# Linear attention: the state's diagonal copied by ScalarE, silu from tanh, two operations moved from GpSimd to VectorE, the first rotation ahead of v, the last tile regrouped

## The chip, the cores and the metric

The kernel runs on the 8 cores of one Trainium2 chip. The input has 2 batches of 1024 tokens of width 512. Four cores share a batch: each of them computes the whole first layer for its batch's 1024 tokens (in an order of tokens of its own), and the second layer's output for a quarter of them. The cores send nothing to each other. The metric is the time of the slowest core in device microseconds.

## The reference, cut to what matters

Layer 0 is a linear attention beside a routed feed-forward layer (32 experts, 6 for each token), and the two meet in a gated sum. Layer 1 (softmax attention beside a ternary feed-forward layer) follows and is left out here.

```python
# x: (2, 1024, 512); H = 16 heads of DK = 32; CHUNK = 64
xn = _layernorm(x, axis=-1)
q = split(xn @ qw + qb); k = split(xn @ kw + kb); v = split(xn @ vw + vb)
g = jax.nn.sigmoid(split(xn @ gw + gb))
q = jax.nn.elu(apply_rope(q)) + 1.0
k = jax.nn.elu(apply_rope(k)) + 1.0
kv = jnp.einsum('bhncd,bhnce->bhnde', kc, vc)     # per chunk of 64 tokens
scum = jnp.cumsum(kv, axis=2)                     # the state, up to and with the chunk
zcum = jnp.cumsum(kc.sum(axis=3), axis=2)
num = jnp.einsum('bhncd,bhnde->bhnce', qc, scum)
den = jnp.einsum('bhncd,bhnd->bhnc', qc, zcum)[..., None] + 1e-06
s = (gc * (num / den)) @ ow + ob
f = shared(xn) + sum over the 6 experts of gate * expert(xn)
x = x + s * silu(f)
xn = _layernorm(x, axis=-1)                       # layer 1 begins
```

## The kernel before, in words

The program is a row of stages, each an `nc.Block` in which every engine has its own list of instructions in order; the engines meet by semaphores only, and all of them meet between blocks. The stage that is changed is `linear_attention` (L952 on); ahead of it are the experts, behind it `layer_norm` for layer 1 (`ln1`, L83 on) and `project_qkv`.

**Tiles.** `linear_attention` goes over NB = 8 tiles of P = 128 tokens, each with two chunks (h = 0, 1) of 64. A tile's 16 heads stand in DC = 4 column groups `c` of 128 columns, with HG = 4 heads of DK = 32 in each. The state is a running sum in PSUM, banks KV and KV + 1: for each column group one product of 128 key columns with 129 columns (128 of v and one of ones), written by `outer` (L1280). Only the diagonal blocks of 32 by 32, where key and value are of one head, belong to the reference.

**Operations of a tile, by name.** VectorE: `bias_qk` (L1141: q and k out of PSUM, 1024 wide), `cosines` (L1147) and, on GpSimd, `sines` (L1042, two halves), whose sum is `turn` (L1160), the rotation. ScalarE's `exps` (L1089, L1091) and VectorE's `map_qk` (L1165) make elu + 1 of it. `bias_v` (L1154) writes v. `state` (L1173, L1175) multiplies the PSUM sums with a mask of zeros and ones, 512 wide and then 16 wide, and writes S, which `outputs` (L1297) multiplies with the turned queries; `divide` (L1182 to L1188) divides. `turn_outputs` (L1305) transposes the quotient, `gate` (L1197) multiplies it with the sigmoid that waits in `m.x`, `high` (ScalarE, L1103) and `low` (GpSimd, L1047) split it into two float16 parts, and `project_out` (L1314 on, 12 products) and `bias_o` (L1220) give s. `fetch` (GpSimd, L1032) gathers the 6 expert rows of each token by six indirect DMAs, `combine` (VectorE, L1206, six instructions) sums them, `sigmoid` (ScalarE, L1109) and `silu_of` (GpSimd, L1051) make silu, `add_x` (GpSimd, L1056 and L1059) adds s * silu to x, which SyncE has loaded again, and `moments_of` (VectorE, L1212 and L1214) takes the mean and variance for `ln1`. ScalarE also sums the absolute ternary weights, two pieces of 1024 in a tile (`side_sum`, L1097).

**Order.** It is written out by hand. In tile j VectorE does state(j,0), bias_qk(j+1), gate(j-1), cosines(j+1), state(j,1), turn(j+1), bias_v(j+1), divide(j), map_qk(j+1), bias_o(j-1), combine(j), moments_of(j-3). GpSimd does sines(j+1), low(j-1), fetch(j+1), add_x(j-2), silu_of(j-1). ScalarE copies the turned queries (L1117), then high(j-1), exps(j+1), sigmoid(j-1), two side sums. TensorE does project(j+1) for q and k (24 products), turn_q(j), outer(j,0), turn_outputs(j-1), half of v's projection of j+1, outer(j,1), the other half, outputs(j,0), outputs(j,1), project_out(j-1). The waits that tie them: outer(j,1) waits for state(j,0), outputs(j,h) for state(j,h), project_out(j-1) for low(j-1) and for bias_qk(j+1), the k part of project(j+2) for bias_o(j-1) (they share a bank), and bias_qk(j+1) for map_qk(j) and for the projection. After the loop there remain, for tiles 6 and 7, bias_o, low, silu_of, add_x and moments. `ln1` takes the moments of the last LATE_TILES = 2 tiles itself.

Behind each `sigmoid` stands a one-element Exp (L1111), so that the table of Exp is loaded again before `exps` needs it.

Of the kernel before, what the change touches and what calls it, by code (L numbers as in the profile page):

```python
# [32 lines left out]
LATE_TILES = 2  # L33
# [554 lines left out]
def experts(nc, m, tag, blocks, further):  # L588
# [4 lines left out]
    with ctx:  # L593
# [40 lines left out]
        def _(sp):  # L634
# [319 lines left out]
def linear_attention(nc, m):  # L954
# [3 lines left out]
    with ctx:  # L958
        sb = lambda name, shape, dt=F32: ctx.enter_context(nc.sbuf_tensor("la_" + name, shape, dt))
        W = P + 1  # L960
        SW = P + HG
# [4 lines left out]
        ahead = sb("ahead", [P, NB])  # L966
# [4 lines left out]
        rows, cos, sin, mask = m.la_rows, m.la_cos, m.la_sin, m.la_mask  # L971
# [3 lines left out]
        v = sb("v", [P, 2, DC, W])  # L975
        qT = sb("qT", [P, DC, P])
        S = sb("S", [P, 2, DC, SW])
# [3 lines left out]
        parts = sb("parts", [P, 2 * K, D])  # L981
        silu = sb("silu", [P, 2, D])
# [5 lines left out]
        ones_set = m.sem("la_ones")  # L988
        part_loaded = [m.sem(f"la_part_loaded{i}") for i in range(2)]
        added = m.sem("la_added")  # L990
        sig_done, silu_done = m.sem("la_sig_done"), m.sem("la_silu_done")
# [13 lines left out]
        LOADS = 4 + 2 + 1  # L1005
# [20 lines left out]
        def _(pool):  # L1026
# [18 lines left out]
            def low(j):  # L1045
                pool.wait_ge(ao_hi, j + 1)
                pool.tensor_tensor(aol[:, j % 2], ag[:, :, :], aoh[:, j % 2], ALU.subtract).then_inc(ao_lo, 1)  # L1047

            def silu_of(j):
                pool.wait_ge(sig_done, j + 1)  # L1050
                pool.tensor_tensor(silu[:, j % 2, :], silu[:, j % 2, :], m.acc[:, j, :], ALU.mult).then_inc(silu_done, 1)  # L1051

# [8 lines left out]
            pool.memset(v[:, :, :, P:W], 1.0).then_inc(ones_set, 1)  # L1061
# [6 lines left out]
            for j in range(NB):  # L1068
                if j and j + 1 < NB:
                    sines(j + 1)  # L1070
                if j:
                    low(j - 1)
# [4 lines left out]
                if j:  # L1077
                    silu_of(j - 1)
            low(NB - 1)
            silu_of(NB - 1)  # L1080
            add_x(NB - 2)
            add_x(NB - 1)

        @block.scalar
        def _(act):
# [1171 lines left out]
```

## Time and profile before

| | |
|---|---|
| median of 3 runs | 713.42 us (709.47, 713.42, 724.31) |
| the profiled execution | 693.23 us, its slowest core's span 691.3 us (core 3) |
| spans of the 8 cores | 679.8 to 691.3 us, granted clock 0.926 to 0.940 |
| busy over the whole span | TensorE 83%, VectorE 71%, ScalarE 50%, GpSimd 46% |
| `linear_attention` on core 3 | first VectorE instruction at 322.5 us, last GpSimd instruction ends at 483.0 us |
| next stage's first instruction | 487.2 us |

The span runs from the first to the last instruction of a core. The profiled execution is taken on its own, so its stage times are read against 693.2 us and not against the median. The page's chain of waits goes back only through the last stage, so the stage of linear attention has to be read from its own stretch: busy time by stretch, and the order in time of each engine.

### The profile page before, as it was taken

The numbers are of one execution on the slowest core, as the hardware profiler recorded it, in microseconds if no ns is written. First come the engines' busy times: TensorE is split into PE (matmuls) and PEld (weight loads), VectorE is DVE, ScalarE is ACT, GpSimd is POOL, SyncE is SP. The second block draws the span as 40 slices with busy tenths as digits, with TensorE's granted clock in tenths as the row PEclk, the third lists the DMA queues.
The fourth block names the chain that finished last, engine by engine and source line by source line (L and its number), as shares of the span: only waits on it lengthen the run. The fifth ranks groups of instructions, "written<-read, shape, count | busy, mean of one in ns | idle before, by whom it ended". The sixth has DMA issues, their size and how long they took to land. (4 is left out here: it accounts for less than half of the span.)

```text
span 691.3 us, 11628 instructions; the slowest of 8 cores (679.8 to 691.3 us)
## 1 busy us (share of the span) xinstructions
PE 576.4 (83%) x4477; PEld 360.6 (52%) x4477; DVE 488.1 (71%) x734; ACT 347.6 (50%) x464; POOL 317.1 (46%) x249
## 2 busy tenths in 40 slices
PE   0499979999999899997989889863477678879996
PEld 0376635777757677773545445441334455534443
DVE  5589972789976877873499788875688556778413
ACT  1443333789675877762145444482543412245772
POOL 0335273333333233101778999994379777500000
PEclk9879989999999999998999999977578779999999
DMA  8497055799999999993355555550690330020000
GB/s 245 143 257 257 1 134 156 198 302 315 316 293 319 287 322 328 318 230 127 92 170 176 160 165 167 168 167 16 197 354 21 135 90 3 0 64 2 4 2 31
DMA packets 44061, 116.38 MB, mean 168 GB/s; under 512 B 7779, under 2 KB 8675, under 8 KB 39520
## 3 DMA queue, kind: packets, MB, share of 16 engines
q1 hardware_dynamic: 35040, 89.90, 41.5%
q0 software_dynamic: 8960, 25.67, 13.2%
q8 instruction: 38, 0.62, 0.4%
q14 instruction: 23, 0.19, 0.1%
HBM read 99.30 MB, written 19.43 MB: 172 GB/s over the span
## 5 line engine op out<-in xcount | busy, mean ns | idle before, releaser
L692 POOL DMA_INDIRECT ex_xg<-rows_scratch,m_tokens x64 | 72.0, 1125 | 130.5 <-PE bank L843 110.0
L782 DVE SCALAR_TENSOR_TENSOR ex_wl<-m_ex_stage,ex_wh 128x2048 f16<-128x2048 f32 x32 | 73.7, 2303 | 21.5 <-ACT ex_wh L713 14.3
L65 PE MATMUL bank<-ex_xT,ex_wh 128*128 128x256 f16 x256 | 69.8, 272 | 1.4 <-DVE ex_wl L782 1.4
L1767 DVE TENSOR_REDUCE m_mx<-bank 128x1 f32<-128x512 f32 (+2 forms) x96 | 49.2, 552 | 29.6 <-PE bank L1879 16.5
L67 PE MATMUL bank<-ex_xT,ex_wl 128*128 128x256 f16 x256 | 69.8, 273 | 0.0
L66 PE MATMUL bank<-ex_xT,ex_wh 128*128 128x256 f16 x256 | 69.8, 273 | 0.0
L1032 POOL DMA_INDIRECT la_parts<-y_scratch,m_slots x48 | 64.1, 1336 | 12.0 <-issue 11.1
L713 ACT ACTIVATE ex_wh<-m_ex_stage 128x2048 f16<-128x2048 f32 x32 | 60.9, 1902 | 4.1 <-PEq L242 4.1
L1742 ACT ACTIVATE m_stage<-bank 128x1024 f32<-128x1024 f32 (+3 forms) x64 | 41.0, 650 | 19.4 <-PE bank L1899 11.7
L65 PE MATMUL bank<-ex_wh,ex_hh 128*128 128x512 f16 x128 | 48.5, 379 | 0.0
L66 PE MATMUL bank<-ex_wl,ex_hh 128*128 128x512 f16 x128 | 48.5, 379 | 0.0
L67 PE MATMUL bank<-ex_wh,ex_hl 128*128 128x512 f16 x128 | 48.5, 379 | 0.0
L739 ACT ACTIVATE ex_y<-bank 128x512 f32<-128x512 f32 x32 | 19.0, 595 | 46.4 <-DMA y_scratch<-ex_y 21.9
L65 PE MATMUL bank<-m_la_parts,m_xhl 128*128 128x512 f16 x96 | 37.9, 395 | 5.0 <-issue 5.0
L843 PE MATMUL bank<-m_ident,ex_xg 128*128 128x128 f16 x512 | 34.0, 219 | 4.9 <-DMA ex_xg<-rows_scratch,m_tokens 3.0
L1206 DVE SCALAR_TENSOR_TENSOR m_acc<-la_parts,m_gates,m_acc 128x512 f32<-128x512 f32 x48 | 37.0, 771 | 1.4
L843 PEld LDWEIGHTS bank<-m_ident,ex_xg 128*128 128x128 f16 x512 | 31.1, 98 | 13.1 <-issue 3.4
L66 PE MATMUL bank<-m_la_parts,m_xhl 128*128 128x512 f16 x96 | 37.9, 395 | 0.0
L67 PE MATMUL bank<-m_la_parts,m_xhl 128*128 128x512 f16 x96 | 37.7, 393 | 0.0
L233 PE MATMUL bank<-m_ident,ln_xt 128*128 128x128 f16 x128 | 14.6, 300 | 27.7 <-POOL ln_xt L214 25.6
L719 ACT ACTIVATE ex_xT<-bank 128x1024 f16<-128x1024 f16 x32 | 32.5, 1016 | 2.4 <-PE bank L843 2.4
L1877 PE MATMUL bank<-m_ks,m_qs 128*128 128x512 f16 (+2 forms) x96 | 28.0, 344 | 6.4 <-DVE m_mx L1767 6.1
(301 smaller groups left out, 1565.6 us busy)
## 6 DMA issues: line engine op xcount, KB each, us to landing
m_ex_stage<-in_WE SPq DMA_DIRECT2D x34, 1024.0 KB
y_scratch<-ex_y SPq DMA_DIRECT2D x32, 512.0 KB
m_x<-in_x SPq DMA_DIRECT2D x16, 256.0 KB, 4.5
la_side<-in_w1T SPq DMA_DIRECT2D x8, 512.0 KB, 6.7
la_side<-in_w2T SPq DMA_DIRECT2D x8, 512.0 KB, 7.1
m_stage<-in_w1T SPq DMA_DIRECT2D x4, 1024.0 KB, 10.0
m_stage<-in_w2T SPq DMA_DIRECT2D x4, 1024.0 KB, 11.2
rows_scratch<-ln_xt SPq DMA_DIRECT2D x8, 256.0 KB, 2.2
```

Source lines behind the costliest of these rows:

```text
L65: pe.matmul(out, w_hi, x_hi, start=start, stop=False, **kw)
L66: pe.matmul(out, w_hi, x_lo, start=False, stop=False, **kw)
L67: return pe.matmul(out, w_lo, x_hi, start=False, stop=stop, **kw)
L692: pool.indirect_dma_start(xg[:, t % XR, :], None, m.rows_dram, bass.IndirectOffsetOnAxis(ap=m.tokens[:, at:at + 1], axis=0), **bound).then ...
L713: act.activation(wh[:, i % WR, :], stage[:, i % SR, :], ACT.Copy, scale=WS).then_inc(w_hi, 1)
L719: act.activation(*turned_tile(i, 0), ACT.Copy).then_inc(evacuated[0], 1)
L782: dve.scalar_tensor_tensor(wl[:, i % WR, :], stage[:, i % SR, :], WS, wh[:, i % WR, :], ALU.mult, ALU.subtract).then_inc(w_lo, 1)
L843: mm = pe.transpose(to[:, a, c, :], xg[:, t % XR, at:at + P], m.ident16[:, :])
L1032: pool.indirect_dma_start(parts[:, j % 2 * K + k, :], None, m.y_dram, bass.IndirectOffsetOnAxis(ap=m.slots[:, j, k:k + 1], axis=0)).then_i ...
L1206: dve.scalar_tensor_tensor(m.acc[:, j, :], parts[:, j % 2 * K + k, :], m.gates[:, j, k:k + 1], m.acc[:, j, :], ALU.mult, ALU.add).then_inc ...
L1742: act.activation(pexp[:, u % 2, :, 0:n].rearrange("p (s h) n -> p s h n", s=2), m.bank[:, at:at + 2, 0:2 * n].rearrange("p s (h n) -> p s ...
L1767: dve.tensor_reduce(to, m.bank[:, max_bank(u), 0:n], AX.X, ALU.max).then_inc(max_done, 1)
```

## The change

`S` and `v` get a new layout: each head has its own 33 columns, 32 of v and one of ones (HW = DK + 1, W = HG * HW = 132). `S` is set to zero once, by a GpSimd memset of 1056 columns. `state` moves from VectorE to ScalarE and copies only the four diagonal blocks: four Copy instructions on 32 partitions each, 2 x 2 x 33 = 132 wide, for each chunk. The mask and its DMA are gone. `low` and `silu_of` move from GpSimd to VectorE. `sigmoid` becomes `tanh_of`: silu(f) = 0.5 * f * (1 + tanh(f / 2)); VectorE computes (tanh + 1) * f, and the factor 0.5 goes into `bias_o` and, once, into the row of ob. The one-element Exp behind each is gone. In tile 0 `turn` stands ahead of `bias_v`. The last tile's work on VectorE is put in another order, and its `add_x` moves from GpSimd to VectorE, as do the moments of tile 6 (LATE_TILES = 1).

```diff
-LATE_TILES = 2
+LATE_TILES = 1
-        W = P + 1
-        SW = P + HG
+        HW = DK + 1
+        W = HG * HW
-        v = sb("v", [P, 2, DC, W])
+        v = sb("v", [P, 2, DC, HG, HW])
-        S = sb("S", [P, 2, DC, SW])
+        S = sb("S", [P, 2, DC, HG, HW])
...
 gpsimd:
-            pool.memset(v[:, :, :, P:W], 1.0).then_inc(ones_set, 1)
+            pool.memset(v[:, :, :, :, DK:HW], 1.0).then_inc(ones_set, 1)
+            pool.memset(S[:, :, :, :, :], 0.0).then_inc(ones_set, 1)
...
             for j in range(NB):
                 if j and j + 1 < NB:
                     sines(j + 1)
-                if j:
-                    low(j - 1)
                 if j and j + 1 < NB:
                     fetch(j + 1)
                 if j >= 2:
                     add_x(j - 2)
-                if j:
-                    silu_of(j - 1)
-            low(NB - 1)
-            silu_of(NB - 1)
+            pool.drain()
             add_x(NB - 2)
-            add_x(NB - 1)
 scalar:
+            def tanh_of(j):
+                act.wait_ge(added, K * (j + 1))
+                if j >= 2:
+                    act.wait_ge(silu_done, j - 1)
+                act.activation(tanh[:, j % 2, :], m.acc[:, j, :], ACT.Tanh, scale=0.5).then_inc(tanh_done, 1)
+            def state(j, h):
+                act.wait_ge(kv_done, 2 * j + h + 1)
+                if j:
+                    act.wait_ge(num_done, 2 * (j - 1) + h + 1)
+                else:
+                    act.wait_ge(ones_set, 2)
+                for i in range(HG):
+                    rows_of = slice(i * DK, (i + 1) * DK)
+                    ins = act.activation(
+                        S[rows_of, h, :, i, :].rearrange("p (b c) e -> p b c e", b=2),
+                        m.bank[rows_of, KV:KV + 2, 0:2 * W].rearrange("p b (c h e) -> p b c h e", h=HG, e=HW)[:, :, :, i, :],
+                        ACT.Copy)
+                ins.then_inc(state_set, 1)
...
                 act.activation(qT[:, :, :], ...).then_inc(qT_sb, 1)
+                state(j, 0)
                 if j:
                     high(j - 1)
+                state(j, 1)
+                if j:
+                    tanh_of(j - 1)
                 if j + 1 < NB:
                     exps(j + 1)
-                if j:
-                    sigmoid(j - 1)
                 for half in range(2):
                     side_sum(2 * j + half)
 vector:
+            def silu_of(j):
+                dve.wait_ge(tanh_done, j + 1)
+                if j >= 2:
+                    dve.wait_ge(o_gated, j - 1)
+                dve.scalar_tensor_tensor(silu[:, j % 2, :], tanh[:, j % 2, :], 1.0, m.acc[:, j, :], ALU.add,
+                                         ALU.mult).then_inc(silu_done, 1)
...
             cosines(0)
+            dve.tensor_scalar(rows[:, 3, :], rows[:, 3, :], 0.5, None, ALU.mult).then_inc(rows_halved, 1)
+            turn(0)
             bias_v(0)
-            turn(0)
             map_qk(0)
             for j in range(NB):
-                state(j, 0)
-                if j + 1 < NB:
+                last = j + 1 == NB
+                if not last:
                     bias_qk(j + 1)
                 if j:
                     gate(j - 1)
-                if j + 1 < NB:
+                if not last:
                     cosines(j + 1)
-                state(j, 1)
-                if j + 1 < NB:
+                if j:
+                    low(j - 1)
+                if not last:
                     turn(j + 1)
                     bias_v(j + 1)
+                if j:
+                    silu_of(j - 1)
                 divide(j)
...
+            combine(NB - 1, range(0, 2))
+            bias_o(NB - 2)
+            gate(NB - 1)
+            combine(NB - 1, range(2, 3))
+            low(NB - 1)
+            combine(NB - 1, range(3, K))
+            moments_of(NB - 4)
+            silu_of(NB - 1)
+            bias_o(NB - 1)
+            add_x(NB - 1)
+            moments_of(NB - 3)
             dve.wait_ge(side_used, SIDES)
             dve.tensor_reduce(m.magnitude[:, :], sums[:, :, :], AX.X, ALU.add)
-            bias_o(NB - 1)
-            moments_of(NB - 3)
+            moments_of(NB - 2)
```

## Rows read from the trace of the kernel before

**Rows 1.** Busy time by stretch: us, each engine (count), then clock, DMA share, GB/s

```profile
338.20:353.10 14.90, 14.15 (x83) 7.96 (x82) 12.32 (x19) 4.75 (x7) 10.74 (x8) 1.00 0.40 118
...
353.10:369.30 16.20, 15.20 (x79) 8.18 (x80) 14.96 (x22) 8.70 (x12) 12.65 (x9) 0.89 0.51 152
...
404.50:423.50 19.00, 16.82 (x84) 8.87 (x82) 15.94 (x24) 8.82 (x12) 17.39 (x13) 0.91 0.56 173
...
423.50:441.10 17.60, 16.31 (x96) 9.31 (x96) 15.01 (x23) 8.70 (x12) 16.02 (x12) 1.00 0.50 142
...
441.10:459.30 18.20, 11.17 (x63) 6.68 (x61) 15.68 (x24) 8.70 (x12) 16.60 (x13) 0.94 0.55 166
...
459.30:483.00 23.70, 12.09 (x53) 7.30 (x52) 12.26 (x24) 10.14 (x14) 15.32 (x13) 0.72 0.22 80
```

**Rows 2.** VectorE's timeline, tile 4: start, us, instruction, [idle before <-releaser]

```profile
404.60 0.66 DVE L1173 TENSOR_TENSOR la_S<-bank,m_la_parts 128x512 f32<-128x512 f32 x1
...
406.99 1.86 DVE L1147 TENSOR_TENSOR la_t<-la_a,m_la_parts 128x1024 f32<-128x1024 f32 x1
...
411.32 2.09 DVE L1160 TENSOR_TENSOR la_a<-la_t 128x1024 f32<-128x1024 f32 x1 [1.78 <-POOL la_t L1042]
...
417.48 4.68 DVE L1206 SCALAR_TENSOR_TENSOR m_acc<-la_parts,m_gates,m_acc 128x512 f32<-128x512 f32 x6
```

**Rows 3.** GpSimd's timeline, tile 4 and the start of tile 5

```profile
411.18 1.15 POOL L1047 TENSOR_TENSOR la_aol<-la_ag,la_aoh 128x512 f16<-128x512 f32 x1
...
412.48 1.80 POOL L1032 DMA_INDIRECT la_parts<-y_scratch,m_slots  x1
...
422.21 1.27 POOL L1056 TENSOR_TENSOR la_s<-la_s,la_silu 128x512 f32<-128x512 f32 x1
...
424.79 1.28 POOL L1051 TENSOR_TENSOR la_silu<-la_silu,m_acc 128x512 f32<-128x512 f32 x1
...
426.01 3.57 POOL L1042 TENSOR_TENSOR la_t<-la_a,m_la_parts 128x512 f32<-128x512 f32 x2
```

**Rows 4.** TensorE's timeline between the transposes of tiles 2 and 3

```profile
385.44 0.66 PE L1305 MATMUL bank<-m_ident,la_ao 128*128 128x128 f32 x4
...
394.20 0.39 PE L65 MATMUL bank<-m_la_parts,la_aoh 128*128 128x512 f16 x1 [2.77 <-POOL la_aol L1047]
...
403.62 0.66 PE L1305 MATMUL bank<-m_ident,la_ao 128*128 128x128 f32 x4
```

**Rows 5.** Groups of ScalarE instructions by shape; its timeline around a Tanh

```profile
L1109 ACT ACT_TABLE_LOAD x8 | 10.3, 1283 | 0.1
...
L1742 ACT ACTIVATE m_stage<-bank 128x128 f32<-128x128 f32 x8 | 2.2, 277 | 1.9 <-PE bank L1899 1.0
...
618.22 1.15 ACT L1736 ACTIVATE tf_tanh<-m_ffn 128x512 f32<-128x512 f32 x2
```

**Rows 6.** The same operations with the other engine at rest: timelines, one group

```profile
343.91 1.30 DVE L1160 TENSOR_TENSOR la_a<-la_t 128x1024 f32<-128x1024 f32 x1 [1.80 <-POOL la_t L1042]
...
325.91 2.50 POOL L1042 TENSOR_TENSOR la_t<-la_a,m_la_parts 128x512 f32<-128x512 f32 x2 [0.74 <-issue]
...
L798 DVE TENSOR_TENSOR ex_hl<-ex_square,ex_hh 128x512 f16<-128x512 f32 x32 | 22.2, 695 | 3.3
```

**Rows 7.** The first tile's VectorE timeline, and the group of a GpSimd memset

```profile
331.16 0.69 DVE L1154 SCALAR_TENSOR_TENSOR la_v<-bank,m_la_parts 128x512 f32<-128x512 f32 x1 [6.18 <-PE bank L67]
...
L1750 POOL MEMSET m_vg<- 128x1024 f32 x1 | 1.0, 956 | 0.3 <-POOLq L1452 0.3
```

**Rows 8.** The last tile's timelines, VectorE and GpSimd

```profile
470.18 5.67 DVE L1206 SCALAR_TENSOR_TENSOR m_acc<-la_parts,m_gates,m_acc 128x512 f32<-128x512 f32 x6
...
471.00 1.15 POOL L1047 TENSOR_TENSOR la_aol<-la_ag,la_aoh 128x512 f16<-128x512 f32 x1 [3.59 <-ACT la_aoh L1103]
...
481.71 1.26 POOL L1059 TENSOR_TENSOR m_x<-m_x,la_s 128x512 f32<-128x512 f32 x1
```

**Rows 9.** The next stage's first moments, VectorE's timeline

```profile
488.09 0.66 DVE L144 BATCH_NORM_STATS2 ln_stats<-m_x 128x6 f32<-128x512 f32 x1
```

More of the change, by code:

```diff
@@ L965, in linear_attention @@
         stats_done = m.sem("la_stats_done")
-        ahead = sb("ahead", [P, NB])
+        ahead = sb("ahead", [P, 1])
         side = sb("side", [P, 2, DC * D // 2])
@@ L970, in linear_attention @@
         side_used = m.sem("la_side_used")
-        rows, cos, sin, mask = m.la_rows, m.la_cos, m.la_sin, m.la_mask
+        rows, cos, sin = m.la_rows, m.la_cos, m.la_sin
         a = sb("a", [P, 2, D])
@@ L1043, in sines @@
                 ins.then_inc(sin_done, 1)
[L1045 to L1051, printed above, removed]
             def add_x(j):
@@ L1127, in _ @@
             high(NB - 1)
-            sigmoid(NB - 1)
+            tanh_of(NB - 1)
         @block.vector
@@ L1166, in map_qk @@
                                          ALU.add).then_inc(mapped, 1)
[L1168 to L1177 removed]
             def divide(j):
                 dve.wait_ge(num_done, 2 * j + 2)
[L1181 to L1182 removed]
+                out = m.bank[:, NUM:NUM + 2, 0:2 * W].rearrange("p b (c h e) -> p b c h e", h=HG, e=HW)
+                for i in range(2):
+                    ins = dve.tensor_scalar(rden[:, i], out[:, i, :, :, DK], 1e-6, None, ALU.add)
+                ins.then_inc(den_eps, 1)
                 dve.wait_ge(den_eps, j + 1)
@@ L1188, in divide @@
                     ins = dve.scalar_tensor_tensor(
-                        to[:, i], out[:, i, :, 0:P].rearrange("p c (h e) -> p c h e", h=HG), AS,
+                        to[:, i], out[:, i, :, :, 0:DK], AS,
                         rden[:, i].unsqueeze(3).broadcast_to([P, 2, HG, DK]), ALU.mult, ALU.mult)
@@ L1198, in gate, with combine @@
                                   m.x[:, j, :].rearrange("p (c t) -> p c t", c=DC), ALU.mult).then_inc(gated, 1)
-            def combine(j):
+            def combine(j, ks=range(K)):
                 dve.wait_ge(part_loaded[j % 2], 16 * K * (j // 2 + 1))
-                for k in range(K):
+                for k in ks:
                     if k:
@@ L1233, in _ @@
                     gate(j - 1)
-                if j + 1 < NB:
+                if not last:
                     cosines(j + 1)
-                state(j, 1)
-                if j + 1 < NB:
+                if j:
+                    low(j - 1)
+                if not last:
                     turn(j + 1)
                     bias_v(j + 1)
+                if j:
+                    silu_of(j - 1)
                 divide(j)
-                if j + 1 < NB:
+                if not last:
                     map_qk(j + 1)
-                if j:
-                    bias_o(j - 1)
-                if j + 1 == NB:
-                    gate(j)
-                combine(j)
-                if j >= 3:
-                    moments_of(j - 3)
+                    if j:
+                        bias_o(j - 1)
+                    combine(j)
+                    if j >= 3:
+                        moments_of(j - 3)
+            combine(NB - 1, range(0, 2))
[9 more added lines that the diff above has]
+            moments_of(NB - 3)
             dve.wait_ge(side_used, SIDES)
             dve.tensor_reduce(m.magnitude[:, :], sums[:, :, :], AX.X, ALU.add)
-            bias_o(NB - 1)
-            moments_of(NB - 3)
+            moments_of(NB - 2)
         @block.tensor
@@ L2171, in constants @@
     c["number"] = every(np.arange(MORE))
-    c["block_mask"] = np.kron(np.eye(HG, dtype=f), np.ones((DK, DK), f))
     tokens = order(part)
```

50 lines of the change are left out of this document (23 added, 27 removed).

## The prediction

> **What bounds the kernel now.** I read the busy time by stretch first, since the whole-span shares mix stages: the changed stage lasts from 322.5 to 483.0 us of the span and hands its end on unhidden, because all engines meet in front of the next stage. A stretch is one tile, counted from VectorE's first `state` to the next. Tile 0 takes 14.9 us, tile 1 16.2 (tile 2 as well), tile 4 19.0 (tile 3 as well), tiles 5 and 6 17.6 and 18.2, the last one with its tail 23.7 [rows 1]. In tile 4 three engines are nearly full: GpSimd 17.39 of 19.0 us, TensorE 16.82, VectorE 15.94 [rows 1]. Next the order in time: VectorE stands 1.78 us before `turn`, waiting for `sines` [rows 2], and GpSimd shows why: from 411.18 it runs `low`, six gathers from 412.48 to 422.21, `add_x`, `silu_of` at 424.79, and only at 426.01 the next `sines` [rows 3]. From 411.18 to the end of that `sines`, 429.58, are 18.4 us with nothing idle but the short gaps between gathers. So GpSimd sets the pace in tiles 3 to 6; VectorE's order does in tiles 1 and 2, where no `add_x` runs. Last TensorE: it stands 2.77 us for `low` [rows 4], which sits on GpSimd behind `sines`.
>
> **A steady tile after the change, engine by engine.**
> - GpSimd keeps `sines` 3.57, gathers 422.21 - 412.48 = 9.73, `add_x` 424.79 - 422.21 = 2.58 [rows 3]. Sum 15.9 us. It loses `low` (1.15) and `silu_of` (426.01 - 424.79 = 1.22).
> - TensorE: transposes of tile 2 to those of tile 3 are 403.62 - 385.44 = 18.18 us; without the 2.77 of waiting 15.4 [rows 4], at the clock of 2.4 GHz. `outputs` is 132 wide before and after, `outer` goes from 129 to 132.
> - VectorE: 15.94 busy [rows 1]. Two `state` pairs go, about 0.75 each by the gap of the starts: -1.5. `low` and `silu_of` come: 0.69 each [rows 6], and one follows the other 0.09 earlier, +1.2. `divide` reads its sums in two instructions: +0.1. `turn` no longer runs beside `low`: 2.09 against 1.30 [rows 2, 6], -0.8. Left 14.9, and some 0.9 of waits on `sines` and `exps`: 15.8.
> - ScalarE: a Copy out of PSUM of 128 columns takes 0.277 us [rows 5], so four in a row at most 1.1 and, overlapped as other rows are, about 0.85; eight are 1.7. Two table loads of 1.28 and the one-element Exp go. It is busy 8.82 of 19.0 now [rows 1], and 8.0 after: no bound. The two Tanh at 618.22 stand among Exps (L1742 before and after) with no load between [rows 5], so Tanh and Exp need none here; they are 1.15 for two, as long as another 512-wide one.
>
> So three engines stand at 15.4 to 15.9. The chain through them: `gate` on VectorE frees `high`, behind which the second state copy waits on ScalarE; that comes about 3.4 us after the tile's start and `outputs` of the second chunk 1.1 later, while `divide` needs it only at 7.1. `project_out` starts then, ahead of where it stands now, and the 2.77 us goes. TensorE loses nothing else.
>
> **A price that no row has: the two moved operations beside `sines`.** `cosines` takes 1.86 beside `sines` [rows 2], and `sines` 3.57 there [rows 3] against 2.50 with VectorE at rest [rows 6]. `low` now comes right behind `cosines`, so still beside `sines`. The low bound is nothing (pace 15.9). The high one is a full meeting, as when `combine` ran into `low`: 5.67 instead of 4.68 [rows 2, 8], so 1.0 us on the chain `sines`, `turn`, and another 0.4 where `add_x` touches `combine`: 17.3. I take 16.3, nearer to the low end, as `low` is short and only its start can meet the second half of `sines`.
> The Trainium skill (SBUF — State Buffer, section "SBUF: two separate sides") says that VectorE with two SBUF inputs and a reading GpSimd operation take an exclusive lock for the whole instruction, the other blocked. The 1.86 and 2.09 above agree. By it `low`, like `cosines`, holds `sines` off for up to 0.69, and the pace would be 16.5 at least.
>
> **The sum, by stretch.**
> - Start. `turn(0)` no longer stands behind `bias_v(0)`, which waits 6.18 us for TensorE [rows 7]; `map_qk(0)` ends some 2.3 us earlier, but TensorE, busy with the q and k products of tile 1 until 336.2, takes it up only then (331.1 and 24 products of 0.215, as 12 of them take 2.6 us elsewhere in the tile): 0.3. That VectorE starts tile 1's `bias_qk` at 336.2, not behind `state(0,0)`, gives 2.0 for the start of the first stretch. The memset of S puts 1.0 us (0.956 for 1024 columns [rows 7]) ahead of `sines(0)`, the first gathers and `sines(1)`: inside stretch 0.
> - Stretch 0: 12.32 busy - 1.5 + 0.1 = 10.9, then 2.1 for `sines(1)` behind the later gathers and 0.9 for `divide` and `exps`: 13.9 instead of 14.9. Gain 1.0.
> - Stretches 1 and 2: 14.96 - 1.5 + 1.2 - 0.8 + 0.1 = 14.0, with 0.9 of waits 14.9 instead of 16.2. Gain 2.6 together.
> - Stretch 3, the first where GpSimd falls behind: 17.0 instead of 19.0. Gain 2.0.
> - Stretches 4 to 6: 3 x 16.3 = 48.9 instead of 54.8. Gain 5.9.
> - Last stretch, 23.7 now [rows 1]. ScalarE does both states without VectorE; `gate(7)` comes at 9.0 us after the start (before, at 10.3). Behind it now come `combine` (5.67 with its collision), `silu_of`, and on GpSimd two `add_x` in a row to 482.97 [rows 8]. Then: `gate` 0.65, one `combine` step beside `add_x(6)` 1.6, `low` 0.7, three steps 2.4, moments 0.8, `silu_of` and `bias_o` 1.3, `add_x(7)` 1.4, two moments and the sum 1.8: 10.7, with 9.0 19.7. Gain 4.0. The moved `combine` steps hide TensorE's last products; if those ran wholly at 1.2 GHz, `bias_o(7)` would be 0.5 late.
> - `ln1` takes one tile's moments less: 0.7 [rows 9], all of it ahead of its root.
> Together 2.0 + 1.0 + 2.6 + 2.0 + 5.9 + 4.0 + 0.7 = 18.2 us. The mask's DMA is hidden behind the experts: 0. Later stages move with the barrier.
>
> The profiled execution goes from 693.2 to 675.0, a ratio of 0.974. The median of the runs lies 20 us above it, in no stage that I can name; with the same gain it goes from 713.4 to 695.2.
>
> **The rivals.**
> - **Collision.** The shared reads cost their upper bound, pace 17.3: 4 stretches x 1.0 and two x 0.5 less, gain 13, 700. For it: rows 2 and 8. Against: `low` is short.
> - **TensorE at half clock.** Its granted clock is 0.91 in tile 4, 0.89 in tile 1, but 1.00 in tiles 0 and 5 [rows 1]; 1.00 is 2.4 GHz, and the rest is a stretch at 1.2 GHz behind a wait. If waits of the new order (k products on `bias_o`) bring the 1.2 GHz stretches into each tile, twelve products at half speed cost about 2.5 us: 15.4 + 2.5 = 17.9 in four stretches, gain 12, 701.
> - **The change doesn't do what it says.** Tanh gets a load of its own, and Exp behind it: 2.57 us ahead of `exps`, where some 2.0 of slack is: 0.5 a tile, gain 15, 698. Against it, rows 5.
> - **Slower: the state copies.** Banded, strided reads of 32 partitions are in no row; the nearest is 0.277 [rows 5]. TensorE hides about 1.3 us of four copies of cost c. To eat the 18.2, the seven stretches must be 18.3 each, (4c - 1.3) x 2 + 15.4 = 18.3, so it decides from c = 0.69. With c = 1.0, 20.8 each, the kernel would be 17 slower, 730. No row comes near.
>
> **How the numbers follow.** Chances: forecast 0.56 (gain 15 to 23), collision 0.18, half clock 0.14, table loads 0.04, a gain under 10 from waits not seen 0.05, slower 0.03. A measurement of this kernel tells about 2%, 14.3 us, from no change. Faster by more: 0.56 + 0.04 and the better edge of the two middle ones, 0.62; within 2%: 0.35; slower: 0.03. The range takes the 23 of a pace of 15.5 off the lower runs (709.5) and the 7 of the poorest middle case off the median: 686 to 707.
>
> **What would show it.** Stretches of 16.3 in tiles 4 to 6, no wait of `project_out` for `low`, eight Copies of about 0.28 in a tile, one table load in the stage, GpSimd over 90% busy from tile 3, last stretch near 19.7. `turn` waiting over 1 us for `sines`, `low` over 1.2 us, or a granted clock below 0.95 would speak for the middle rivals. Wrong altogether if `outputs` waits for ScalarE's copies in every tile.

## The result, and the profile after

The kernel became faster, by 0.6 of what was forecast: the ratio of the changed kernel to the one before is 0.9845 (95% interval 0.9828 to 0.9862), where 0.974 was forecast. The medians of all runs, 699.92 us before and 698.45 after, hold executions in which some cores ran at a lower granted clock; the ratio leaves these out, and without them the kernel before took 688.3 to 690.4 us and the changed one 678.5 to 679.8. So the gain is 10.7 us instead of 18.2. The whole interval lies below 1, and the gain of 1.6% lies within the 2% to which the prediction gave a chance of 0.35. The profiled execution went from 693.23 to 678.63 us. Its slowest core is now core 6, span 676.8 us, granted clock 0.933 to 0.943 over the cores; before it was core 3. The stage begins 1.8 us earlier in the new trace, which is small against the spread of the eight cores (314.3 to 322.5 us before, 313.0 to 321.4 after), so the terms are compared inside the stage. About 1 us more of the 14.6 between the two profiled executions lies in other stages. Times are from one `bias_qk` on VectorE to the next, then from the `gate` of tile 6 to the stage's last instruction, then to the next stage's first, and last `ln1` up to its first normalized tile.

| | before | after | measured | forecast |
|---|---|---|---|---|
| start | 16.45 | 13.32 | -3.1 | -2.0 |
| stretch 0 | 14.89 | 15.12 | +0.2 | -1.0 |
| stretches 1, 2 | 16.22, 16.22 | 15.15, 17.13 | -0.2 | -2.6 |
| stretch 3 | 18.98 | 17.95 | -1.0 | -2.0 |
| stretches 4 to 6 | 19.00, 17.55, 18.18 | 17.95 each | -0.9 | -5.9 |
| last stretch | 22.98 | 21.06 | -1.9 | -4.0 |
| up to the next stage | 4.29 | 0.31 | -4.0 | 0 |
| `ln1` | 3.24 | 2.43 | -0.8 | -0.7 |
| sum | 168.0 | 156.3 | -11.7 | -18.2 |

The stage without `ln1` takes 153.9 us on this core and 153.3 to 154.2 on the others (before 164.8, and 163.5 to 165.7). So its sum holds for all eight. In the changed kernel the first two lines vary among cores, from 13.2 to 14.8 and from 14.1 to 15.1, and their sum is 28.2 to 28.9; before, it was 30.5 to 32.3. Stretches 3 to 6 took 71.8 us together after and 73.7 before.

In a tile of the steady part VectorE is now the pace. Busy time by stretch: us, each engine (count), then clock, DMA share, GB/s.

```profile
334.00:349.10 15.10, 15.10 (x93) 9.15 (x92) 10.94 (x16) 8.68 (x20) 12.79 (x11) 1.00 0.53 146
364.30:381.40 17.10, 17.10 (x99) 9.60 (x98) 16.85 (x21) 9.29 (x21) 13.60 (x10) 1.00 0.70 221
399.40:417.30 17.90, 16.12 (x89) 9.01 (x88) 17.62 (x23) 8.24 (x17) 13.61 (x10) 1.00 0.55 162
435.30:453.20 17.90, 14.40 (x77) 9.73 (x74) 17.62 (x23) 8.25 (x17) 14.87 (x11) 0.83 0.55 162
453.20:474.30 21.10, 10.74 (x36) 4.91 (x36) 16.45 (x29) 5.70 (x12) 4.52 (x4) 0.74 0.09 26
```

The columns after the length are TensorE's products, its weight loads, VectorE, ScalarE, GpSimd. VectorE is busy 17.62 of 17.9 us, where the forecast had 14.9; GpSimd 13.61, where it had 15.9. The clock is 1.00 in one of the two steady tiles (the third line) and 0.83 in the other (the fourth), and the tile is as long. VectorE's timeline shows what fills it, here the whole tile (an "x6" is a row of six instructions with its time from the first start to the last end):

```profile
399.38 1.21 DVE L1145 SCALAR_TENSOR_TENSOR la_a<-bank,m_la_parts 128x1024 f32<-128x1024 f32 x1
...
401.10 1.92 DVE L1151 TENSOR_TENSOR la_t<-la_a,m_la_parts 128x1024 f32<-128x1024 f32 x1
402.95 1.76 DVE L1220 TENSOR_TENSOR la_aol<-la_ag,la_aoh 128x512 f16<-128x512 f32 x1
404.63 1.21 DVE L1164 TENSOR_TENSOR la_a<-la_t 128x1024 f32<-128x1024 f32 x1
...
406.37 0.67 DVE L1227 SCALAR_TENSOR_TENSOR la_silu<-la_tanh,m_acc 128x512 f32<-128x512 f32 x1
...
409.92 6.67 DVE L1201 SCALAR_TENSOR_TENSOR m_acc<-la_parts,m_gates,m_acc 128x512 f32<-128x512 f32 x6
...
417.32 1.21 DVE L1145 SCALAR_TENSOR_TENSOR la_a<-bank,m_la_parts 128x1024 f32<-128x1024 f32 x1
```

No line of this tile has an idle time in brackets: VectorE waits for nobody. But three of its operations are longer than alone: `cosines` 1.92 (as before, [rows 2]), `low` 1.76 instead of 0.69, and `combine` 6.67 instead of 4.68. GpSimd's timeline of the same tile names the partners:

```profile
400.67 3.49 POOL L1043 TENSOR_TENSOR la_t<-la_a,m_la_parts 128x512 f32<-128x512 f32 x2 [2.58 <-DVE la_a L1145]
404.31 1.25 POOL L1033 DMA_INDIRECT la_parts<-y_scratch,m_slots  x1 [0.15 <-issue]
...
411.79 1.27 POOL L1033 DMA_INDIRECT la_parts<-y_scratch,m_slots  x1 [0.30 <-issue]
413.07 1.29 POOL L1049 TENSOR_TENSOR la_s<-la_s,la_silu 128x512 f32<-128x512 f32 x1
414.43 1.60 POOL L1052 TENSOR_TENSOR m_x<-m_x,la_s 128x512 f32<-128x512 f32 x1
```

`sines` (L1043) runs from 400.67 to 404.16, over `cosines` and most of `low`; `add_x` (L1049, L1052) runs from 413.07 to 416.03, inside `combine`. Before, `combine` ended at 422.16 [rows 2] and `add_x` began at 422.21 [rows 3], right behind it: the gathers of that time filled the interval. Now GpSimd is free earlier, has only six gathers (8.76 us, 9.73 before) between `sines` and `add_x`, and falls into `combine` in each tile from stretch 2 on. In stretches 0 and 1, where no `add_x` meets it, `combine` is still 4.68. Over the stage:

```profile
L1201 DVE SCALAR_TENSOR_TENSOR m_acc<-la_parts,m_gates,m_acc 128x512 f32<-128x512 f32 x48 | 46.6, 970 | 1.3
```

These are 48 instructions at a mean of 970 ns; before, the same 48 took 37.0 us, 771 ns each. Those 9.6 us are more than the whole shortfall of 6.5 us.

### The profile page after: what moved, and what is told of

The parts are those of the page before. It is cut to its first block and busy times, and to the rows that moved or that the text cites. A ratio compares the mean times of both kernels' runs of the same rounds, so it can differ in the third digit from the quotient of the medians.

```text
span 676.8 us, 11670 instructions; the slowest of 8 cores (665.5 to 676.8 us)
## 1 busy us (share of the span) xinstructions
PE 575.4 (85%) x4477; PEld 360.1 (53%) x4477; DVE 500.3 (74%) x729; ACT 343.8 (51%) x504; POOL 307.8 (45%) x232
## 5 line engine op out<-in xcount | busy, mean ns | idle before, releaser
L691 POOL DMA_INDIRECT ex_xg<-rows_scratch,m_tokens x64 | 88.1, 1377 | 116.7 <-PE bank L842 93.7
L1033 POOL DMA_INDIRECT la_parts<-y_scratch,m_slots x48 | 60.0, 1249 | 13.4 <-issue 12.7
L1201 DVE SCALAR_TENSOR_TENSOR m_acc<-la_parts,m_gates,m_acc 128x512 f32<-128x512 f32 x48 | 46.6, 970 | 1.3
L65 PE MATMUL bank<-m_la_parts,m_xhl 128*128 128x512 f16 x96 | 37.2, 388 | 5.4 <-issue 5.3
L233 PE MATMUL bank<-m_ident,ln_xt 128*128 128x128 f16 x128 | 14.6, 299 | 27.4 <-POOL ln_xt L214 25.3
L66 PE MATMUL bank<-m_la_parts,m_xhl 128*128 128x512 f16 x96 | 36.9, 385 | 0.0
L67 PE MATMUL bank<-m_la_parts,m_xhl 128*128 128x512 f16 x96 | 36.9, 384 | 0.0
L1906 PE MATMUL bank<-m_ks,m_qs 128*128 128x512 f16 (+2 forms) x96 | 28.2, 348 | 6.1 <-DVE m_mx L1796 5.9
```

The lines of the kernel that those rows point to most:

```text
L65: pe.matmul(out, w_hi, x_hi, start=start, stop=False, **kw)
L66: pe.matmul(out, w_hi, x_lo, start=False, stop=False, **kw)
L67: return pe.matmul(out, w_lo, x_hi, start=False, stop=stop, **kw)
L691: pool.indirect_dma_start(xg[:, t % XR, :], None, m.rows_dram, bass.IndirectOffsetOnAxis(ap=m.tokens[:, at:at + 1], axis=0), **bound).then ...
L1033: pool.indirect_dma_start(parts[:, j % 2 * K + k, :], None, m.y_dram, bass.IndirectOffsetOnAxis(ap=m.slots[:, j, k:k + 1], axis=0)).then_i ...
L1201: dve.scalar_tensor_tensor(m.acc[:, j, :], parts[:, j % 2 * K + k, :], m.gates[:, j, k:k + 1], m.acc[:, j, :], ALU.mult, ALU.add).then_inc ...
```

## The experiments

Each diff is against the changed kernel, except one that says so. Ratios are to the kernel before.

**`add_x` kept out of `combine`, first by making it small.** In tiles 0 to 5 it works on one column, and the other columns' part of the sum is left out.

```diff
-                pool.tensor_tensor(s[:, j % 2, :], s[:, j % 2, :], silu[:, j % 2, :], ALU.mult).then_inc(o_gated, 1)
+                n = 1 if j < NB - 2 else D
+                pool.tensor_tensor(s[:, j % 2, 0:n], s[:, j % 2, 0:n], silu[:, j % 2, 0:n], ALU.mult).then_inc(o_gated, 1)
...
-                pool.tensor_tensor(m.x[:, j, :], m.x[:, j, :], s[:, j % 2, :], ALU.add).then_inc(x_added, 1)
+                pool.tensor_tensor(m.x[:, j, 0:n], m.x[:, j, 0:n], s[:, j % 2, 0:n], ALU.add).then_inc(x_added, 1)
```

> The changed kernel, but GpSimd's two add_x operations of tiles 0 to 5 work on 1 column instead of 512 (the other columns of those tiles' x are left unchanged, that part of the sum is left out). Theory, collision: combine is 6.67 us in tiles 2 to 6 only because add_x, which reads SBUF, runs beside it; then combine falls to 4.68 in each of them, VectorE stays the pace, and a tile goes from 17.95 to 15.95 us (five stretches, -10 us, ratio to before near 0.971). Rival, gathers: combine is slowed by what the indirect DMAs do beside it; then it stays at 6.6 and the tile at 17.9, ratio 0.985.

Ratio 0.9689 (0.9628 to 0.9751). VectorE's timeline of one tile:

```profile
398.26 1.76 DVE L1221 TENSOR_TENSOR la_aol<-la_ag,la_aoh 128x512 f16<-128x512 f32 x1
...
405.24 4.68 DVE L1202 SCALAR_TENSOR_TENSOR m_acc<-la_parts,m_gates,m_acc 128x512 f32<-128x512 f32 x6
```

`combine` is back at 4.68, `low` stays at 1.76, and stretches 3 to 6 take 16.0, 15.96, 15.96 and 15.98 instead of 17.95. The stage takes 144.2 us, 9.7 less. So the meeting of `add_x` and `combine` costs 2.0 us a tile, and without it the pace is a little below the forecast's 16.3.

**`add_x` kept out by a wait**, with all of its work: it starts only when `combine(j)` is through.

```diff
+                if 2 <= j < NB - 1:
+                    pool.wait_ge(added, K * (j + 1))
```

> The changed kernel with one wait more: in tiles 2 to 6 GpSimd's add_x(j-2) starts only when combine(j) is done, so it runs beside moments, bias_qk and gate, each of which reads at most one operand from SBUF. Theory, collision by two SBUF inputs: combine is 4.68, bias_qk and gate keep 1.21 and 0.68 although add_x runs beside them, sines start some 0.6 us later than they do relative to the tile; tile 16.2 us in place of 17.95, stage 9 us shorter, ratio to before near 0.972. Rival, any VectorE instruction is slowed by GpSimd: bias_qk or moments grow by the 2 us that combine loses and the tile stays near 17.9, ratio 0.985. Rival, GpSimd's chain: sines behind the later add_x become the pace and turn waits over 1.5 us, tile over 17.5.

`combine` takes 4.68 again, stretches 4 to 6 take 16.7 to 16.8, where 16.2 was expected. The stage takes 145.9 to 147.1 us on six cores, 149.5 on core 7 and 153.8 on core 5. No ratio can be given: core 5, the slowest, stood once for 5.21 us ahead of a `bias_o`, waiting for something that the trace puts down only as remote, and the four executions spread from 671.2 to 695.4 us. What that one wait was stays open. VectorE's timeline on core 0:

```profile
410.33 1.21 DVE L1147 SCALAR_TENSOR_TENSOR la_a<-bank,m_la_parts 128x1024 f32<-128x1024 f32 x1
411.46 0.68 DVE L1194 TENSOR_TENSOR la_ag<-bank,m_x 128x512 f32<-128x512 f32 x1
...
413.30 1.76 DVE L1222 TENSOR_TENSOR la_aol<-la_ag,la_aoh 128x512 f16<-128x512 f32 x1
416.31 1.30 DVE L1166 TENSOR_TENSOR la_a<-la_t 128x1024 f32<-128x1024 f32 x1 [1.25 <-POOL la_t L1043]
```

On the same core, GpSimd runs `add_x` from 409.67 to 412.29, beside the first two of these. Both read one operand out of PSUM ("bank"), and both keep their 1.21 and 0.68. So `add_x` costs VectorE nothing beside operations with one input in SBUF. What is left is a wait of `turn` for `sines`, which now starts behind `add_x`: 16.7 instead of the 15.96 above.

**The wait, and `bias_v` between `cosines` and `low`**, so that an operation that reads PSUM stands beside `sines`.

```diff
+                if not last:
+                    bias_v(j + 1)
                 if j:
                     low(j - 1)
...
-                    bias_v(j + 1)
```

> add_x held until combine is done, as in addx_wait, and bias_v(j+1), which reads one operand from SBUF and one from PSUM, is put between cosines and low, where it can run beside sines. Theory, collision: in addx_wait turn waited 1.24 us for sines behind the two colliding operations; bias_v fills 0.6 of it, tiles 3 to 6 go from 16.7 to 16.1 us, stage from 146.3 to about 143.5, ratio to before near 0.965. Rival: v's projection is not there yet (it ended 5 us ahead of bias_v, so this is unlikely) or GpSimd's chain add_x, sines, gathers of 16.1 us is already the pace and nothing is gained: 16.7 again, ratio 0.970.

Ratio 0.9768 (0.9738 to 0.9798), some 5 us better than the changed kernel, and the intervals of the two don't overlap: of the versions that do the whole computation and have a ratio, this is the fastest. Against the wait alone it shows no gain: its stage takes 145.0 to 147.4 us. VectorE's timeline:

```profile
436.07 1.32 DVE L1153 TENSOR_TENSOR la_t<-la_a,m_la_parts 128x1024 f32<-128x1024 f32 x1
437.85 0.69 DVE L1160 SCALAR_TENSOR_TENSOR la_v<-bank,m_la_parts 128x512 f32<-128x512 f32 x1 [0.46 <-PE bank L67]
438.46 0.68 DVE L1222 TENSOR_TENSOR la_aol<-la_ag,la_aoh 128x512 f16<-128x512 f32 x1
440.38 1.23 DVE L1166 TENSOR_TENSOR la_a<-la_t 128x1024 f32<-128x1024 f32 x1 [1.24 <-POOL la_t L1043]
```

And GpSimd's:

```profile
436.26 4.01 POOL L1043 TENSOR_TENSOR la_t<-la_a,m_la_parts 128x512 f32<-128x512 f32 x2
440.43 2.04 POOL L1033 DMA_INDIRECT la_parts<-y_scratch,m_slots  x1 [0.15 <-issue]
442.77 0.95 POOL L1033 DMA_INDIRECT la_parts<-y_scratch,m_slots  x1 [0.30 <-issue]
```

`low` is down from 1.76 to 0.68, yet the stretch is 16.64, as good as before the move, where 16.1 was expected: `turn` waits the same 1.24 for `sines`. GpSimd has become the pace, as the rival had it: `sines` 4.01, six gathers, `add_x`, with nothing between them but the short gaps at the gathers. The fastest version thus still leaves GpSimd's own losses: `sines` takes 2.50 alone [rows 6].

**`sines` made small instead**, on one head from tile 2 on, the rest of the rotation's second term left out.

```diff
+                n = 1 if j >= 2 else 2 * H0
...
-                    sn = sin[:, j, r, :].unsqueeze(1).broadcast_to([P, 2 * H0, HALF])
-                    ins = pool.tensor_tensor(out[:, :, r, :], heads[:, :, 1 - r, :], sn, ALU.mult)
+                    sn = sin[:, j, r, :].unsqueeze(1).broadcast_to([P, n, HALF])
+                    ins = pool.tensor_tensor(out[:, 0:n, r, :], heads[:, 0:n, 1 - r, :], sn, ALU.mult)
```

> The changed kernel, but sines of tiles 2 to 7 work on one head of 32 (the rest of the rotation's second term is left out). Theory, collision: cosines falls from 1.92 to 1.23 and low from 1.76 to 0.69, the tile from 17.95 to 16.2 with combine still at 6.67, since add_x still runs beside it; ratio near 0.972. Rival: low and cosines are long for another reason (low's float16 output, its wait on ScalarE's high); then they stay at 1.76 and 1.92 and the tile at 17.9.

Ratio 0.9762 (0.9724 to 0.9801), from two executions. `cosines` 1.22 and `low` 0.68, `combine` still 6.71; stretches 3 to 5 take 16.20. VectorE gains 0.7 + 1.07 = 1.8 us a tile, which is 17.95 - 16.20: the collisions with `sines` cost nearly as much as those with `add_x`. (Stretch 6 took 17.96 on this core, with a `combine` of 8.46: behind the last gathers `add_x` of tiles 4 and 5 follow each other on GpSimd, from 440.47 to 446.76, and both fall into `combine`.)

**Both made small.**

> The changed kernel with both of GpSimd's colliding operations narrowed: sines of tiles 2 to 7 on one head of 32 and add_x of tiles 0 to 5 on one column (the rest of both is left out). Theory, collision: nothing of GpSimd runs beside VectorE's two-operand instructions any more, cosines 1.23, low 0.69, combine 4.68; VectorE's own work in a tile is 17.95 - 2.0 - 1.75 = 14.2 us, and TensorE, with 15.4 us of products in a tile, becomes the pace: 15.4 with bias_qk waiting for the projection. Rival: VectorE stays the pace at 14.2, because TensorE's sum in a tile is less than I read.

No ratio can be given. On core 0 (granted clock 0.949) VectorE's busy time falls to 14.22 and the stretch to 15.3:

```profile
374.80:391.00 16.20, 16.20 (x96) 9.43 (x95) 14.31 (x24) 8.58 (x18) 8.46 (x10) 1.00 0.68 190
391.00:406.30 15.30, 15.30 (x90) 8.70 (x89) 14.22 (x23) 8.10 (x18) 7.65 (x10) 1.00 0.67 190
```

TensorE is busy for all of it: 15.3 at a granted clock of 1.00 is its own time, and the forecast had worked out 15.4 from [rows 4]. The stage takes 140.5 us there, and 139.7 to 140.8 on the other cores.

**`low` and `silu_of` back on GpSimd** in tiles 0 to 6, the rest as changed (`silu_of` there is a plain product, so the 1 that is added to tanh is left out).

```diff
+            def low(j):
+                pool.wait_ge(ao_hi, j + 1)
+                pool.tensor_tensor(aol[:, j % 2], ag[:, :, :], aoh[:, j % 2], ALU.subtract).then_inc(ao_lo, 1)
...
+                if j:
+                    low(j - 1)
...
+                if j:
+                    silu_of(j - 1)
```

> The changed kernel with low and silu_of of tiles 0 to 6 back on GpSimd at their places of before (silu_of there is the product with tanh alone, the added 1 is left out); ScalarE still copies the state, and the last tile stays as changed. Theory, three full engines: VectorE falls to about 16 us of work in a tile, but GpSimd has sines 3.5, low 1.15, gathers 9 to 9.7, add_x 2.6, silu_of 1.25, so it is the pace again at about 18.2; tiles 3 to 6 as before the change (18.2 to 19.0), TensorE waits for low again; ratio near 0.989. Rival: the state's move is what made the tiles shorter; then they stay at 17.9 or fall to 16, ratio 0.985 or less.

Ratio 0.9843 (0.9811 to 0.9875): the same as the changed kernel. Stretches 4 to 6 take 18.30, 18.26 and 18.18, and VectorE's timeline has the old picture:

```profile
410.06 2.09 DVE L1178 TENSOR_TENSOR la_a<-la_t 128x1024 f32<-128x1024 f32 x1 [3.70 <-POOL la_t L1043]
...
416.21 4.68 DVE L1215 SCALAR_TENSOR_TENSOR m_acc<-la_parts,m_gates,m_acc 128x512 f32<-128x512 f32 x6
```

`turn` waits 3.70 us for `sines`, `combine` is clean. Stretches 3 to 6 take 73.8 us together, as in the kernel before. So the move of the two operations is worth 2 us in these tiles as the change has it, and nothing in the ratio: stretches 1 and 2 take 15.54 and 15.63 here instead of 15.15 and 17.13, since no `add_x` falls into `combine`. It took GpSimd's chain off and put the collisions in its place.

**`state` back on VectorE**, as eight copies of the diagonal blocks at the places where it stood before.

```diff
-                act.wait_ge(kv_done, 2 * j + h + 1)
+                dve.wait_ge(kv_done, 2 * j + h + 1)
...
-                    ins = act.activation(
+                    ins = dve.tensor_copy(
...
+                state(j, 0)
...
+                state(j, 1)
```

> The changed kernel with the eight diagonal copies of a tile on VectorE, at state's old places, everything else as changed. Theory, VectorE is the pace in every tile from 1 on: a 128-wide operation out of PSUM takes 0.29 there, in a row about 0.2, so 0.85 for four and some 1.7 for eight in a tile; tiles of 19.6 in place of 17.95, seven of them, ratio to before near 1.002. Rival: ScalarE's copies cost waits of their own (TensorE stands 1.15 us for the second of them in each tile), so that taking them away gives part of it back: 18.5, ratio 0.991.

Ratio 1.0046 (1.0025 to 1.0067), stretches of 19.5 us. Four copies take 1.20 on VectorE, a tile 2.4; `low`, which then stands behind them, is back at 0.69. So 17.95 + 2.4 - 1.07 = 19.3, near the 19.5. Given the rest of the change, state's move to ScalarE is worth some 14 us. It doesn't carry the change alone, as the steady tiles show: stretches 3 to 6 take 73.7 us before, 73.8 with state's move and without the other (the run above), 78 to 80 with the other and without state's, and 71.8 with both. There the two moves pay only together, and only 2 us.

**Sigmoid with its table loads again.**

```diff
-                act.activation(tanh[:, j % 2, :], m.acc[:, j, :], ACT.Tanh, scale=0.5).then_inc(tanh_done, 1)
+                act.activation(tanh[:, j % 2, :], m.acc[:, j, :], ACT.Sigmoid).then_inc(tanh_done, 1)
+                act.activation(ahead[:, 0:1], m.gate_bias[:, 0:1], ACT.Exp)
```

> The changed kernel with Sigmoid in place of Tanh, the one-element Exp behind it and no halving: two table loads in each tile again, both ahead of exps. Theory: ScalarE is at rest 2.2 us ahead of exps, and exps have next to no room behind turn (divide ends as they end), so of the 2.8 us of loads and Exp some 0.4 to 0.6 us per tile reach map_qk: tiles of 18.4 in place of 17.95, ratio 0.988. Rival, hidden: the loads lie in ScalarE's idle time altogether, 17.95 again, ratio 0.985. Rival, order: they push exps by the full 2.8 us, tile 20, ratio 1.00.

Ratio 0.9913 (0.9882 to 0.9943), the stage 4.6 us longer. Stretches 3 to 5 take 18.3 instead of 17.95, and stretch 6 takes 20.06, since there `add_x` of tiles 4 and 5 both fall into `combine`:

```profile
449.53 8.43 DVE L1202 SCALAR_TENSOR_TENSOR m_acc<-la_parts,m_gates,m_acc 128x512 f32<-128x512 f32 x6
```

So nearly half of the 4.6 us is one more collision, and the loads themselves reach a steady tile with 0.35 us. ScalarE's timeline:

```profile
404.52 1.13 ACT L1110 ACTIVATE la_S<-bank 32x132 f32<-32x132 f32 x4
405.67 1.28 ACT L1098 ACT_TABLE_LOAD   x1
406.97 0.63 ACT L1098 ACTIVATE la_tanh<-m_acc 128x512 f32<-128x512 f32 x1
407.61 1.28 ACT L1099 ACT_TABLE_LOAD   x1
408.91 0.20 ACT L1099 ACTIVATE la_ahead<-m_gate_bias 128x1 f32<-128x1 f32 x1
```

A load is 1.28, with 0.02 ahead of it and 0.02 behind. In the changed kernel the copies end at 403.00 and Tanh starts at 403.03, with no load between. The Trainium skill (ScalarE: Activation LUTs, section "What ACT_TABLE_LOAD costs") gives the same 1283 ns, and with a drain 2.66 us for a switch; here the two loads with the gaps about them are 2.6 us, 1.3 for a switch, and the measurement decides.

**The wait between two stages.** In the kernel before, GpSimd stood for 4.25 us between its last instruction, which ended at 481.71 + 1.26 [rows 8], and the next stage. The change puts a `pool.drain()` behind GpSimd's last gathers, which the prediction didn't price. It was tried alone on the kernel before:

```diff
             low(NB - 1)
+            pool.drain()
             silu_of(NB - 1)
```

> The kernel before with one line more: a drain of GpSimd between low and silu_of of the last tile, where it stands idle for 4.4 us anyway. Theory, drain: the 4.3 us between GpSimd's last instruction (482.97) and the next stage (487.26) are GpSimd's own wait for its earlier work, the gathers above all, and can be had earlier; the gap falls to about 0.3 us as in the changed kernel, ratio 0.994. Rival, last in: the gap comes whenever GpSimd is the last engine to arrive at the meeting, whatever it has drained; then it stays at 4.3 and the ratio is 1.000.

Ratio 0.9952 (0.9914 to 0.9989). GpSimd's timeline at the stage's end:

```profile
476.26 1.26 POOL L1059 TENSOR_TENSOR m_x<-m_x,la_s 128x512 f32<-128x512 f32 x1
478.16 0.10 POOL L208 MEMSET ln_warm<- 128x1 f32 x1 [0.64 <-POOLq L958]
```

It is 0.64 instead of 4.25: with the drain, the wait is had where GpSimd stands idle for ScalarE's sigmoid anyway (4.44 us ahead of `silu_of` of tile 7). And the drain left out of the changed kernel:

```diff
-            pool.drain()
```

> The changed kernel without its GpSimd drain ahead of add_x(6). Theory, drain: GpSimd's last instruction ends at 465.7, VectorE's at 474.3; a drain of 4.3 us at the stage's end has 8.6 us of room behind VectorE's tail, so nothing changes, gap 0.3 us and ratio 0.985 as with it; the drain only matters if GpSimd is late. Rival, the drain line itself is the gain: the gap is 4.3 again and the ratio 0.991.

Ratio 0.9846 (0.9785 to 0.9907), the wait 0.31 with it or without it. GpSimd's last instruction ends 8.6 us ahead of VectorE's in the changed kernel, since the last `add_x` has moved to VectorE, and whatever GpSimd waits out at the end of its list is over by then:

```profile
464.07 1.59 POOL L1052 TENSOR_TENSOR m_x<-m_x,la_s 128x512 f32<-128x512 f32 x1
474.55 0.10 POOL L208 MEMSET ln_warm<- 128x1 f32 x1 [8.89 <-POOLq L957]
```

These two lines are of the changed kernel, drain included. The gain of 4.0 us is therefore one that the move gives alone, and the drain alone gives 3.6 of it. What the 4 us are made of is not shown by these runs, only that a drain can be put ahead.

**The last tile in the old order**, with `low`, `silu_of` and `add_x` of tile 7 on GpSimd and two late tiles, the drain kept (the added 1 is left out in tile 7).

```diff
-LATE_TILES = 1
+LATE_TILES = 2
...
+            add_x(NB - 1)
...
-            combine(NB - 1, range(0, 2))
...
+            combine(NB - 1)
```

> The changed kernel with the last tile's order of before: low, silu_of (without the added 1) and both add_x of tile 7 on GpSimd, combine in one piece, moments of two tiles in the next stage; the early drain stays. Theory: the stage's end then is GpSimd's again, from gate(6) some 23 us as before in place of 21.1, and the next stage has 0.8 us more of moments: 2.7 us longer, ratio 0.989; the gap to the next stage stays near 0.4 us, because the drain has been had. Rival: the new tail's own collision (low 1.75 and combine 1.38 beside add_x(6)) has eaten its gain; then the two are the same, ratio 0.985.

Ratio 0.9861 (0.9816 to 0.9906). On cores 2 and 4 the wait between the stages is still under 0.4 us, the stage takes 155.4 to 155.8 us (153.3 to 154.2 in the changed kernel) and `ln1` 3.24 instead of 2.43. So the new tail is worth some 2 us and the moments 0.8, as the table has it; the ratio, from three executions, agrees with that and with no difference.

**`bias_v` ahead of `turn` in tile 0**, as before.

```diff
-            turn(0)
             bias_v(0)
+            turn(0)
```

> The changed kernel with bias_v(0) ahead of turn(0) again. Theory: TensorE does not take up map_qk(0)'s result before it has done tile 1's q and k products, and 1.5 us of room is there; bias_v(0) ahead delays turn by about 1.2 us, so the first stretch stays at 13.3 to 14.8 us (its spread over the cores): the reordering is worth 0. Rival, the forecast's 0.3 us or more: the first stretch grows beyond that spread.

One execution, 678.23 us. The start takes 13.15 to 14.78 us over the eight cores, 13.2 to 14.8 in the changed kernel: this part of the change is worth nothing that shows.

## Why the prediction was right and wrong, by its own steps

- **What held**: the direction, the wait of `project_out` for `low`, which is 0.60 us instead of 2.77 [rows 4], and that no table load stands in a tile. GpSimd was to stay the pace, at 16.3, and that did not hold: VectorE is the pace.
- **The step that failed is the price of what meets in SBUF**, which the prediction added to GpSimd's chain alone (15.9 + 0.4 = 16.3). For `low` beside `sines` its bounds were 0 and 1.0; it is 1.76 - 0.69 = 1.07. For `add_x` beside `combine` the upper bound was 0.4, as if they only touched; it is 6.67 - 4.68 = 2.0. Both fall on VectorE: its own time of the forecast gives 14.9 + 1.1 + 2.0 = 18.0, and 17.95 was measured; the 0.9 of waits was filled. The rival "collision" named the kind and was too cheap at 17.3.
- **Why `add_x` was missed.** The 5.67 of the last tile [rows 8] was read as the price of one meeting, and it was right for one. But the prediction didn't work out where `add_x` falls in the new tile. Counted from the end of `sines`, `add_x` started at 11.0 before [rows 3] and `combine` ran from 6.3 to 11.0 [rows 2], so that they missed each other by 0.05 us, and by as little in tiles 2, 3, 5 and 6. Now `low` no longer stands between and the gathers are a little shorter: `add_x` starts at 8.9 and `combine` at 5.8.
- **The rule.** In the changed kernel the operations with two inputs in SBUF on VectorE (`cosines`, `low`, `combine`) were 0.7 to 1.1 us longer for each GpSimd operation of 512 columns that they ran into, and those with one input in PSUM were not (`gate` here, `bias_qk` in the run with the wait). Which of the two grows depends on which starts first: in tile 5 of the kernel before, `cosines` began 0.01 us ahead of `sines` and kept 1.22 (the line stands below), and `sines` took 3.57 [rows 3] instead of 2.50 [rows 6]. The Trainium skill (SBUF — State Buffer, section "SBUF: two separate sides") says that such a pair excludes each other for a whole instruction, and the trace agrees. The prediction's "16.5 at least" counted `low` alone; for `combine` it would have had to count the two operations of `add_x`, about 1.3 each, so up to 2.6, where 2.0 was measured.
- **The sums of VectorE and TensorE** held once the meetings are priced: 14.9 + 1.1 = 16.0 against 15.96 with `add_x` small; with `sines` small, which also brings `cosines` from 1.92 to 1.22, some 14.2 + 2.0 against 16.20; and 15.4 against 15.3 for TensorE with both small. GpSimd's 15.9 was 0.7 short: where it is the pace, its chain takes 16.64, with `sines` at 4.01 instead of 3.57.
- **GpSimd "over 90% busy from tile 3"** was wrong: 13.6 of 17.9, 76%, since another engine had become the pace.
- **ScalarE's copies** are 0.28 each as taken, but four take 1.13 and not 0.85: they don't overlap. The prediction called itself wrong altogether if `outputs` waits for the copies in every tile. TensorE does stand 1.15 for the second set in tiles 4 and 5 (one is shown below), and not in every tile; the stretch is VectorE's all the same. The slower rival's c of 0.69 is far off.
- **Stretches 3 to 6** gained 1.9 instead of 7.9, and stretch 2 lost 0.9 instead of gaining 1.3: it is the first in which an `add_x` meets `combine`. Together these are 8.2 us short.
- **Start and stretch 0** gave 2.9 together where 3.0 was forecast, split differently: the first stretch ends where TensorE's products for tile 1 come, as forecast (13.7 after the start, measured 13.3). The 0.3 for the moved `turn(0)`, which the prediction's sum doesn't contain, wasn't there.
- **The last stretch** gave 1.9 of 4.0. `gate` of tile 7 came 9.3 us in (9.0 forecast), and the rest took 11.7, not 10.7, with `low` at 1.75 beside `add_x(6)` and a `combine` step at 1.38. The other 0.7 of the shortfall is a matter of counting: the forecast's 23.7 [rows 1] began at a `state`, 0.7 ahead of the `gate` from which the table counts.
- **Not foreseen at all**: the 4.0 us of the wait between the stages, which had stood in the table of before as the distance from 483.0 to 487.2. Without them the gain would have been 7.7, 10.5 short. That the total came as near as it did is luck to this extent.
- **The forecast time** of 695.2 us lies 3 us from the median of all the changed kernel's runs, 698.45, and that is luck too: it was worked out from a median of 713.4 before, and the ten runs of the kernel before have a median of 699.9.
- **Half clock**: the granted clock was 1.00 in stretches 0 to 4 and 0.90 and 0.83 in stretches 5 and 6, which are no longer than stretch 4; TensorE had slack. **The load of a table**: none.

The line behind the rule, VectorE in tile 5 of the kernel before:

```profile
426.00 1.22 DVE L1147 TENSOR_TENSOR la_t<-la_a,m_la_parts 128x1024 f32<-128x1024 f32 x1
```

ScalarE's timeline behind the point on the copies, in the changed kernel:

```profile
401.87 1.13 ACT L1109 ACTIVATE la_S<-bank 32x132 f32<-32x132 f32 x4
403.03 0.63 ACT L1098 ACTIVATE la_tanh<-m_acc 128x512 f32<-128x512 f32 x1
```

And TensorE's, with its waits for the copies and for `low`:

```profile
403.06 1.11 PE L1326 MATMUL bank<-la_S,la_qT 128*64 128x132 f32 x8 [1.15 <-ACT la_S L1109]
404.77 0.39 PE L65 MATMUL bank<-m_la_parts,la_aoh 128*128 128x512 f16 x1 [0.60 <-DVE la_aol L1220]
```

## What to carry to other kernels

When an engine gets shorter, place everything that it still does anew on the time axis and read what it then runs beside; a gain on GpSimd can be spent wholly on VectorE, instruction against instruction. Put operations that read PSUM beside GpSimd's, and those with two inputs in SBUF where GpSimd has no large operation of its own; then sum up GpSimd's chain again, since here it became the pace at 16.64. Read the distance between two stages as a term of its own: GpSimd's end cost 4 us here that could be spent earlier, where it stood idle.

## What the runs showed of the hardware

- GpSimd's operations of 512 columns (1.27 us) lengthened VectorE's operations with both inputs in SBUF by up to 1.1 each (0.7 to 1.1 in the changed kernel), those of `combine` with its third, per-row factor included, and left operations with one input in PSUM at 1.21 and 0.68. Where VectorE's operation started first, it kept its 1.22 and GpSimd's grew, 3.57 instead of 2.50.
- It works in the other direction on the issue of gathers as well: 0.95 for most, up to 2.04 beside `turn`, up to 1.85 beside `map_qk`, 1.27 for some of those beside `combine`.
- GpSimd, last at the end of the stage, stood 4.25 us ahead of the next; with a drain placed where it is idle, 0.64.
- Four small copies out of PSUM (32 x 132) take 1.13 us on ScalarE and 1.20 on VectorE.
